# Attention and mixture of experts on one core: the order of side work and scatters in the first attention stage

## The chip, the cores and the metric

One core of a Trainium2 chip runs the whole program. The metric is the device time in microseconds (us), the median of several runs. The core has a matrix engine (TensorE, in the profile PE), a vector engine (VectorE, DVE), a scalar engine (ScalarE, ACT), GpSimd (POOL) and a queue engine (SyncE, SP) that only issues transfers. Each engine works through its own instructions in the order in which they are written, and they meet at semaphores: a signal is a counter that one instruction raises and another waits for.

## What is computed

The input x has 4 x 1024 rows of 128 columns. The rows are normalised, and from them come rotary attention with 16 heads of 8 columns, and a mixture of 8 experts of which each row uses two. Both are added to x.

```python
def reference(...):
    def _L0_attn_ref(x, Wq, Wk, Wv):
        q, k, v = heads(x @ Wq.T), heads(x @ Wk.T), heads(x @ Wv.T)
        q = q * cos + _rotate_half_interleaved(q) * sin
        k = k * cos + _rotate_half_interleaved(k) * sin
        attn = jax.nn.softmax(jnp.einsum('bhnd,bhmd->bhnm', q, k) * D ** (-0.5), axis=-1)
        return jnp.einsum('bhnm,bhmd->bhnd', attn, v).transpose(0, 2, 1, 3).reshape(B, N, C)

    def _L0_ffn_ref(x, w1, b1, w2, b2, w3, b3, gate_w, gate_b):
        gate_weights = jax.nn.softmax(x @ gate_w + gate_b, axis=-1)
        topk_vals, topk_idx = jax.lax.top_k(gate_weights, TOP_K)
        h = jax.nn.gelu(jnp.einsum('bse,neh->bsnh', x, w1) + b1, approximate=False)
        h = jax.nn.gelu(jnp.einsum('bsnh,nhk->bsnk', h, w2) + b2, approximate=False)
        expert_out = jnp.einsum('bsnh,nhe->bsne', h, w3) + b3
        ...
    xn = _layernorm(x, axis=-1)
    return x + _L0_attn_ref(xn, ...) + _L0_ffn_ref(xn, ...)
```

## The kernel before, in words

**Three stages.** Attention is cut into 16 steps, one for a batch and four heads. Steps 0 to 8 are the first stage, then all experts run (39 slot tiles of 256 rows, in `Fori` loops), and steps 9 to 15 are the last stage. The experts have to wait until every row has been sorted into its slot, and this sorting, with much else, is done beside the first stage.

**A block.** A step has 16 blocks: two halves of the queries, times eight tiles of 128 keys. This text numbers the blocks of the first stage through, 0 to 143, so block n is block n mod 16 of step n div 16. TensorE's list for block n is: the scores of block n + 1 (line 1236, four matmuls, one a head), then the block's job if it has one, then the values of block n (line 1251). ScalarE takes two exponentials a block (line 624, 128x1024 each). Scores of the next block need the exponentials of the last one out of PSUM, and values need the exponentials of their own block.

**Jobs.** All jobs go through one PSUM bank (`aux_ps`): TensorE raises `aux_done`, VectorE reads the bank and raises `aux_read`, and the next job waits for that. `plan_jobs` lays down the block of each job by hand. The jobs of interest are `plain` g, part (line 1199, half of the projection of a key or query piece g; pieces 4 to 15 are made here), `turn` (line 1260, one each half step), `count` (lines 1207 and 1208), `norm` of a pair of pieces (line 1173: two matmuls over the squares of pieces 2p and 2p + 1, for a bound on the scores) and `bound`.

**A piece.** After both halves of `plain` g, VectorE has written a cosine and a sine part (lines 824 and 828), SP exchanges odd and even partitions of the latter by two transfers (`exchange_rows`, line 374), and in the block that `JOINS` names the piece is joined: VectorE adds (line 836), and POOL runs `rotate`, `low_part` and `square` (lines 481, 490, 492 and 500). Even pieces and odd pieces have a semaphore each (`sq_made0`, `sq_made1` for the squares, and likewise the others). SP stores the piece to HBM (`store_parts`, line 326, 1 MB) after POOL is done with line 492, at a place in its list some blocks behind the join. SP's list also has the loads of keys and queries of the next step (line 339), and in it nothing overtakes.

**Routing and scatter.** VectorE sorts the rows into slots in 19 small pieces, `route(0)` to `route(18)`. The last but two writes `slot_i` and raises `routed` to 1, the last writes `expert_i` and raises it to 2. POOL then scatters the 32 row tiles to HBM, two indirect transfers a tile (line 523), at the blocks of `plan_scatter`; the scatter of block n also waits until TensorE has done the values of block n. POOL's scatters and its share of the joins are one list, in the order of blocks. In the last stage POOL gathers the expert outputs, five tiles a step (line 562), and VectorE adds them (line 1069).

## Time and profile before

| | us |
|---|---|
| median of 3 runs | 659.24 (658.75 to 659.26) |
| the profiled execution | 658.75 |
| its span, from the first to the last instruction | 657.0 |
| before the first exponential | 24.3 |
| first stage, blocks 0 to 143 | 24.3 to 307.7 |
| experts | 307.7 to 446.7 |
| last stage's exponentials | 446.7 to 648.8 |

So 1.75 us lie around the span, and the median is 0.49 us above the profiled execution. In the views a row gives a start, a length, the engine and line, what is written and read, a count, and in brackets the idle time before it with what ended it.

### The profile page before, as it was taken

The page shows a single profiled execution, that of the slowest core. Times are in us where ns is not written, and L with a number is a line of the kernel's source. Part 1 is how long each engine was busy: PE and PEld are TensorE (multiplying, and loading weights), DVE is VectorE, ACT ScalarE, POOL GpSimd, SP SyncE. Part 2 cuts the span into 40 slices and gives each one's busy share as a digit, 9 for nine tenths or more (in the row PEclk, how much of TensorE's full clock was granted, in tenths as well). Part 3 has the DMA queues.
Part 4 walks back from the last instruction along what each step waited for, and adds up shares of the span by engine and source line. Part 5 has one row for each costly group of instructions (what it writes and reads, how often), then busy time and mean ns, then how long its engine had stood idle before and what let it go on. Part 6 is the DMA issues. An engine that isn't in the chain of part 4 may idle for free.

```text
span 657.0 us, 12779 instructions
## 1 busy us (share of the span) xinstructions
PE 608.7 (93%) x4240; PEld 267.3 (41%) x4240; DVE 237.9 (36%) x696; ACT 557.5 (85%) x625; POOL 216.9 (33%) x235
## 2 busy tenths in 40 slices
PE   8899999989898988888999999999999999999995
PEld 6323332222222222223888888883222222222221
DVE  5665235574232222113555555550122021212304
ACT  3799999999999999998554555559999999999995
POOL 2610003153677767641122122123333323333210
PEclk9999999999999999999999999999999999999999
DMA  7645502442345444774233333311212121121204
GB/s 221 188 166 186 199 33 73 161 152 97 137 143 202 159 151 149 244 236 105 65 72 79 73 72 79 73 56 32 76 54 66 43 70 56 56 67 62 64 17 131
DMA packets 86121, 71.71 MB, mean 109 GB/s; under 512 B 47680, under 2 KB 61792, under 8 KB 86080
## 3 DMA queue, kind: packets, MB, share of 16 engines
q1 hardware_dynamic: 79392, 56.92, 28.7%
q0 software_dynamic: 5968, 13.51, 6.1%
q10 hardware_dynamic: 720, 0.71, 0.5%
q8 instruction: 27, 0.44, 0.3%
q14 instruction: 14, 0.11, 0.0%
HBM read 33.51 MB, written 33.42 MB: 102 GB/s over the span
## 4 chain that ended last, share of the span: by engine, by line
PE 54%; ACT 27%; issue 15%; DVE 2%; ACTq 1%; DMA 1%; SPq 0%; DVEq 0%
ACT probs L660 15%; PE ps L1251 12%; ACT probs L624 11%; PE ps L1274 10%; PE ps L1236 6%; PE ps L1284 5%; PE ps L1267 5%; PE ps L1359 4%; PE ps L1343 3%; PE ps L1199 2%; PE ps L1163 2%; PE ps L1260 1%; PE ps L1157 1%; PE ps L1173 1%; DVE o_sb L840 1%
## 5 line engine op out<-in xcount | busy, mean ns | idle before, releaser
L624 ACT ACTIVATE probs<-ps 128x1024 f32<-128x1024 f32 x288 | 272.2, 1037 | 12.9 <-PE ps L1236 8.7
L660 ACT ACTIVATE probs<-ps 128x1536 f32<-128x1536 f32 (+1 forms) x154 | 201.9, 1449 | 0.2 <-issue 0.2
L1251 PE MATMUL ps<-probs,v_st 128*32 128x512 f32 x1152 | 157.4, 604 | 20.7 <-ACT probs L624 12.2
L641 ACT ACTIVATE work<-ps,work 128x256 f32<-128x256 f32 x156 | 70.7, 474 | 65.7 <-PE ps L1274 65.2
L1359 PE MATMUL ps<-probs,v_st 128*32 128x512 f32 x896 | 119.2, 604 | 1.8 <-DVE v_st L766 1.2
L562 POOL DMA_INDIRECT work<-slots_y_d,slot_i x64 | 60.4, 944 | 121.4 <-PE ps L1359 78.1
L1343 PE MATMUL ps<-q_st,k_st 32*128 32x512 f32 x448 | 77.5, 495 | 11.1 <-ACT probs L660 10.8
L523 POOL DMA_INDIRECT slots_x_d<-xn_all,slot_i x64 | 62.2, 973 | 54.8 <-PE ps L1251 42.0
L1236 PEld LDWEIGHTS ps<-q_st,k_st 32*128 32x128 f32 x576 | 27.8, 181 | 127.7 <-ACT probs L624 94.8
L1236 PE MATMUL ps<-q_st,k_st 32*128 32x512 f32 x576 | 72.8, 495 | 5.7 <-ACT probs L624 3.7
L1343 PEld LDWEIGHTS ps<-q_st,k_st 32*128 32x128 f32 x448 | 29.0, 181 | 115.5 <-ACT probs L660 102.6
L1274 PE MATMUL ps<-work 128*128 128x256 f32 x312 | 73.9, 380 | 0.1
L545 POOL DMA_DIRECT2D slots_y_d<-work x39 | 27.9, 714 | 121.8 <-DVE work L988 117.3
L840 DVE COPY o_sb<-ps 128x512 f32<-128x512 f32 x32 | 22.1, 691 | 103.4 <-PE ps L1359 62.3
L1274 PEld LDWEIGHTS ps<-work 128*128 128x128 f32 x312 | 56.3, 190 | 6.4 <-ACT work L641 0.3
L481 POOL TENSOR_TENSOR work<-work 128x512 f32<-128x512 f32 x15 | 19.3, 1288 | 92.7 <-DMA work<-work 81.2
L1251 PEld LDWEIGHTS ps<-probs,v_st 128*32 128x32 f32 x1152 | 24.4, 108 | 62.0 <-ACT probs L624 42.0
L846 DVE RECIPROCAL o_rec<-ps 128x16 f32<-128x16 f32 x32 | 8.2, 257 | 99.8 <-PE ps L1260 94.1
L1284 PE MATMUL ps<-work 128*128 128x128 f32 x312 | 41.2, 275 | 0.2 <-issue 0.2
L1284 PEld LDWEIGHTS ps<-work 128*128 128x128 f32 x312 | 38.3, 191 | 5.0 <-issue 0.5
L1267 PE MATMUL ps<-work 128*128 128x256 f32 x156 | 40.1, 380 | 0.0
L1267 PEld LDWEIGHTS ps<-work 128*128 128x128 f32 x156 | 29.6, 190 | 4.8 <-issue 0.8
(152 smaller groups left out, 437.9 us busy)
## 6 DMA issues: line engine op xcount, KB each, us to landing
k_d<-parts SPq DMA_DIRECT2D x8, 1024.0 KB
q_d<-parts SPq DMA_DIRECT2D x8, 1024.0 KB
q_st<-q_d SPq DMA_DIRECT2D x30, 256.0 KB
k_st<-k_d SPq DMA_DIRECT2D x30, 256.0 KB
slots_x_d<-parts SPq DMA_DIRECT2D x5, 1024.0 KB, 7.0
work<-slots_x_d SPq DMA_DIRECT2D x80, 64.0 KB, 2.2
slots_y_d<-work POOLq DMA_DIRECT2D x39, 128.0 KB, 2.2
work<-work SPq DMA_DIRECT2D x24, 128.0 KB
```

Source lines behind the costliest of these rows:

```text
L523: nc.gpsimd.indirect_dma_start(out=slots_x_d, out_offset=bass.IndirectOffsetOnAxis(ap=slot_i[:, c, i:i + 1].bitcast(U32), axis=0), in_=xn_ ...
L562: nc.gpsimd.indirect_dma_start(out=gath[:, GATHER * c + k, :], out_offset=None, in_=slots_y_d, in_offset=bass.IndirectOffsetOnAxis(ap=slot ...
L624: nc.scalar.activation(probs[:, j % PROB_RING, 2 * pair:2 * pair + 2, :], score_slot(j, pair).rearrange("p (h n) -> p h n", h=2), ACT.Exp, ...
L641: ins = nc.scalar.activation(dst[:, par, k, :], src[k][:, 0:ST], ACT.Gelu, bias=b12_st[:, par, n, k:k + 1])
L660: nc.scalar.activation(group_probs(phase, g)[:, 0:size, :], group_slot(g)[:, 0:size * HALF].rearrange("p (h n) -> p h n", n=HALF), ACT.Exp ...
L1236: ins = nc.tensor.matmul(score_slot(j, h // 2)[:, (h % 2) * HALF:(h % 2 + 1) * HALF], k_st[32 * h:32 * h + ROWS, mt * P:(mt + 1) * P], q_s ...
L1251: ins = nc.tensor.matmul(o_ps[32 * h:32 * h + 32, :], v_st[:, mt, h, :], probs[:, j % PROB_RING, h, :], start=(mt == 0), stop=(mt == MT - 1))
L1267: nc.tensor.matmul(h1_ps[m][:, 0:ST], w1_sb[:, par, m * P:(m + 1) * P], xsT[:, par, :], start=True, stop=True).then_inc(S["l1_done"], 1)
L1274: ins = nc.tensor.matmul(h2_ps[m][:, 0:ST], w2_sb[:, par, k, m * P:(m + 1) * P], h1[:, par, k, :], start=(k == 0), stop=(k == 1))
L1284: ins = nc.tensor.matmul(y_ps[par][:, m * C:(m + 1) * C], h2[:, par, k, m * P:(m + 1) * P], w3_sb[:, par, k, :], start=(k == 0), stop=(k = ...
L1343: ins = nc.tensor.matmul(group_slot(g)[:, n * HALF:(n + 1) * HALF], k_st[32 * h:32 * h + ROWS, mt * P:(mt + 1) * P], q_st[32 * h:32 * h + ...
L1359: ins = nc.tensor.matmul(o_ps[32 * h:32 * h + 32, :], v_st[:, mt, h, :], group_probs(phase, half * HALF_GROUPS + g)[:, n, :], start=(mt == ...
```

## The change

The numbers in `plan_jobs` and `plan_scatter` move, and with them instructions of TensorE, VectorE, POOL and SP. No instruction is added or taken away, and up to block 40 nothing moves.

- The pieces 8 to 15: joins at blocks 70, 77, 84, 91, 98, 105, 112, 119 before, and 69, 75, 81, 88, 94, 101, 107, 113 now. A join stood 4 blocks behind its second `plain` (3 for piece 9), and stands 3 behind it now. The norms 4 to 7 move from blocks 82, 95, 109, 123 to 79, 92, 106, 117.
- `count` moves from block 52 to 58, the first half of `plain` 7 from 53 to 52, and the 19 routing pieces from blocks 35 to 67 to blocks 35 to 70. `route(16)` stood in block 64 and stands in 68, `route(18)` stood in 67 and stands in 70.
- The scatters stood at blocks 66, 68, then 72, 74, 76 and so on (three a join) up to 137. Now they stand at 68, 70, 72, 74, 76, 78 and so on up to 132. The first waits for `routed` at 2 where it waited for 1.
- `score_bound` moves from block 126 to 122 and `bound` from 130 to 124. SP's stores stand two blocks behind their join and not three, and the first loads of scattered rows (line 363) at block 137 and not 138. The gathers of the last stage wait for blocks three earlier.

```diff
--- before.py
+++ after.py
@@ -55,7 +55,6 @@
 WARM = 10
 WARM_AGAIN = 4
 WARM_LATE = (3, 1)
-FIRST_JOIN, JOIN_EVERY = 70, 7
 
 
 def heads_of(g):
@@ -90,8 +89,8 @@
 def plan_jobs():
 
     turns = {BLOCKS * t + MT + 1 for t in range(SPLIT)} | {BLOCKS * t + 1 for t in range(1, SPLIT)}
-    fixed = {0: ("values", 0, 2), 7: ("norm", 0), 16: ("norm", 1), 50: ("norm", 2), 62: ("norm", 3), 52: ("count",),
-             BLOCKS * 8 + 2: ("bound",)}
+    fixed = {0: ("values", 0, 2), 7: ("norm", 0), 16: ("norm", 1), 50: ("norm", 2), 62: ("norm", 3), 58: ("count",),
+             BLOCKS * 7 + 12: ("bound",)}
     joins = {}
 
     def place(job, n):
@@ -104,14 +103,14 @@
             place(("rows", b, half), places[half])
         for k in range(BT // 2):
             place(("values", b, k), places[2 + k])
-    for g, places in enumerate(((36, 38, 41), (39, 42, 45), (46, 51, 54), (53, 55, 58)), 4):
+    for g, places in enumerate(((36, 38, 41), (39, 42, 45), (46, 51, 54), (52, 55, 58)), 4):
         for part in range(2):
             place(("plain", g, part), places[part])
         joins[places[2]] = g
+    n = 63
     for g in range(8, 16):
-        n = FIRST_JOIN + JOIN_EVERY * (g - 8)
-        place(("plain", g, 0), n - 6)
-        place(("plain", g, 1), n - 4)
+        n = place(("plain", g, 0), n)
+        n = place(("plain", g, 1), n + 3) + 3
         joins[n] = g
         if g % 2:
             place(("norm", g // 2), n + 4)
@@ -126,16 +125,19 @@
 JOBS, JOINS = plan_jobs()
 AUX = {job: n for n, job in enumerate([JOBS[p] for p in sorted(JOBS)] + [("turn", SPLIT - 1, 1)])}
 ROUTE_EXP = (2, 5)
-ROUTE = {divmod(block, BLOCKS): n for n, block in enumerate((35, 40, 41, 43, 44, 47, 48, 49, 50, 54, 56, 57, 59, 60, 61, 63, 64, 66, 67))}
+ROUTE = {divmod(block, BLOCKS): n for n, block in enumerate((35, 40, 43, 44, 47, 49, 50, 53, 56, 59, 60, 61, 63, 64, 66, 67, 68, 69, 70))}
 
 
 def plan_scatter():
 
-    places = [FIRST_JOIN - 4, FIRST_JOIN - 2]
-    for k in range(STEPS // 2):
-        places += [FIRST_JOIN + JOIN_EVERY * k + n for n in (2, 4, 6)]
-    places += [places[-1] + 2 * n for n in range(1, TILES - len(places) + 1)]
-    return {n: i for i, n in enumerate(places)}
+    joins = [t * BLOCKS + j for t, j in JOINS]
+    starts, n = {}, max(t * BLOCKS + j for t, j in ROUTE) - 2
+    for i in range(TILES):
+        while n in joins or n in starts:
+            n += 1
+        starts[n] = i
+        n += 2
+    return starts
 
 
 EXPERT_LOADS = tuple(BLOCKS * (SPLIT - 2) + n for n in (11, 13, 15, 18, 19, 20, 21, 22))
@@ -399,7 +401,7 @@
                         sp.wait_ge(S["scores_done"], t * UNITS + 2 * j)
                         sp.dma_start(slots_x_d[r * 8 * ST:(r + 1) * 8 * ST, :].rearrange("(p a j) c -> p a (j c)", p=P, a=4),
                                      parts[:, :, 3, :].bitcast(F32)).then_inc(S["x_zeroed"], 16)
-                    g = JOINS.get(divmod(t * BLOCKS + j - 3, BLOCKS))
+                    g = JOINS.get(divmod(t * BLOCKS + j - 2, BLOCKS))
                     if g is not None:
                         store_parts(g)
                     job = JOBS.get((t, j), ("none",))
@@ -417,7 +419,7 @@
                     if t * BLOCKS + j in EXPERT_LOADS:
                         sp.wait_ge(S["scores_done"], t * UNITS + 2 * j)
                         load_expert(EXPERT_LOADS.index(t * BLOCKS + j))
-                    if (t, j) == (SPLIT - 1, MT + 2):
+                    if (t, j) == (SPLIT - 1, MT + 1):
                         sp.wait_ge(S["aux_read"], AUX[("bound",)] + 1)
                         sp.wait_ge(S["x_scattered"], 16 * 2 * TILES)
                         for n in range(2):
@@ -525,7 +527,7 @@
                         in_=xn_all[:, i, :], in_offset=None).then_inc(S["x_scattered"], 16)
 
             starts = plan_scatter()
-            assert max(starts) <= (SPLIT - 1) * BLOCKS + MT + 2
+            assert max(starts) <= (SPLIT - 1) * BLOCKS + MT + 1
             for t in range(SPLIT):
                 for j in range(BLOCKS):
                     if (t, j) in JOINS:
@@ -536,7 +538,7 @@
                     if i is not None:
                         if i == 0:
                             pool.wait_ge(S["x_zeroed"], 16 * (SLOT_ROOM // 8))
-                            pool.wait_ge(S["routed"], 1)
+                            pool.wait_ge(S["routed"], 2)
                         block_done(t * BLOCKS + j)
                         scatter(i)
 
@@ -557,7 +559,7 @@
                 if i >= 1:
                     pool.wait_ge(S["combined"], i)
                 for k in range(min(GATHER, TILES - GATHER * i)):
-                    block_done((SPLIT + i) * BLOCKS + 3 * k)
+                    block_done((SPLIT + i) * BLOCKS + 3 * k - 3)
                     for c in range(2):
                         nc.gpsimd.indirect_dma_start(
                             out=gath[:, GATHER * c + k, :], out_offset=None, in_=slots_y_d,
@@ -1030,7 +1032,7 @@
                         stage_back(n, n, e, True)
                     if (t, j) in ROUTE:
                         route(ROUTE[(t, j)])
-                    elif (t, j) == (7, 14):
+                    elif (t, j) == (7, 10):
                         score_bound()
             for n in range(2):
                 turn_rows(n, n, 0, True)
```

**POOL, from the square of piece 7 to the rotation of piece 8.** Line 481 is `rotate`, 490 and 492 are `low_part`, 500 is `square`, 523 is a scatter. In the changed file the same lines are 483, 492, 494, 502 and 525. Before:

```order
L500 TENSOR_TENSOR squares<-work 128x512 [waits aux_done,rot_made1]
L523 DMA slots_x_d<-xn_all,slot_i 10240x128 [waits pv_done,routed,x_zeroed]
L523 DMA slots_x_d<-xn_all,slot_i 10240x128
L523 DMA slots_x_d<-xn_all,slot_i 10240x128 [waits pv_done]
L523 DMA slots_x_d<-xn_all,slot_i 10240x128
L481 TENSOR_TENSOR work<-work 128x512 [waits sq_made0,exchanged0,again_made0,lo_made0]
L490 TENSOR_TENSOR parts<-work,parts 128x512 [waits parts_stored0,hi_made0,rot_made0]
```

Now:

```order
L502 TENSOR_TENSOR squares<-work 128x512 [waits aux_done,rot_made1]
L525 DMA slots_x_d<-xn_all,slot_i 10240x128 [waits pv_done,routed,x_zeroed]
L525 DMA slots_x_d<-xn_all,slot_i 10240x128
L483 TENSOR_TENSOR work<-work 128x512 [waits sq_made0,exchanged0,again_made0,lo_made0]
L492 TENSOR_TENSOR parts<-work,parts 128x512 [waits parts_stored0,hi_made0,rot_made0]
```

One tile is scattered ahead of the join of piece 8 and not two, and the join stands behind the wait for `routed`. The next join has three tiles ahead of it in both.

**VectorE, from the writing of `slot_i` to that of `expert_i`.** Lines 824 and 828 read a `plain` out of PSUM, 836 joins a piece, 846 and 848 serve a `turn`. Before:

```order
L921 CAST slot_i<-rs 128x64 [waits dve_chain]
L846 RECIPROCAL o_rec<-ps 128x16 [waits aux_done]
L848 TENSOR_TENSOR attn_all<-ps,o_rec 128x128 [waits norm_chain]
L824 TENSOR_TENSOR work<-ps,work 128x256 [waits rot_made0,hi_made0,aux_done,aux_read]
L828 SCALAR_TENSOR_TENSOR work<-ps,work 128x256 [waits sq_made0,again_made0,lo_made0]
L923 TENSOR_TENSOR rcmp<-r8,cst 128x320
L924 TENSOR_REDUCE rt<-rcmp 128x40 [waits dve_chain]
L926 TENSOR_SCALAR expert_i<-rt 128x40 [waits dve_chain]
L836 TENSOR_TENSOR parts<-work 128x512 [waits parts_stored0,exchanged0,routed]
```

Now:

```order
L923 CAST slot_i<-rs 128x64 [waits dve_chain]
L826 TENSOR_TENSOR work<-ps,work 128x256 [waits hi_made1,rot_made1,aux_done]
L830 SCALAR_TENSOR_TENSOR work<-ps,work 128x256 [waits sq_made1,again_made1,lo_made1]
L838 TENSOR_TENSOR parts<-work 128x512 [waits parts_stored0,exchanged0]
L925 TENSOR_TENSOR rcmp<-r8,cst 128x320
L926 TENSOR_REDUCE rt<-rcmp 128x40 [waits dve_chain]
L928 TENSOR_SCALAR expert_i<-rt 128x40 [waits dve_chain]
L842 COPY o_sb<-ps 128x512 [waits pv_done,routed]
```

The reading of the first half of piece 9 (block 69) and the join of piece 8 now stand ahead of the last two routing pieces.

**SyncE, around the loads for step 5 (block 80).** Line 326 (now 328) stores a piece, 374 (376) exchanges, 339 (341) loads keys or queries. Before, from the exchange of piece 9:

```order
L374 DMA work<-work 64x512 [waits hi_made1,rot_made1,aux_read]
L374 DMA work<-work 64x512
L339 DMA k_st<-k_d 128x512 [waits scores_done] x2
L339 DMA q_st<-q_d 128x512
L326 DMA q_d<-parts 512x1x512 [waits lo_made1,again_made1,hi_made1]
L374 DMA work<-work 64x512 [waits hi_made0,rot_made0,aux_read]
```

Now:

```order
L376 DMA work<-work 64x512 [waits hi_made1,rot_made1,aux_read]
L376 DMA work<-work 64x512
L341 DMA k_st<-k_d 128x512 [waits scores_done]
L328 DMA q_d<-parts 512x1x512 [waits lo_made1,again_made1,hi_made1]
L376 DMA work<-work 64x512 [waits hi_made0,rot_made0,aux_read]
L376 DMA work<-work 64x512
L341 DMA k_st<-k_d 128x512 [waits scores_done]
L341 DMA q_st<-q_d 128x512
```

The store of piece 9, which waits for POOL, and the exchange of piece 10 have moved ahead of the second key load and the query load.

## Rows read from the trace of the kernel before

**Rows 1.** The page, part 5: engine, line, count | busy, mean ns | idle.

```profile
L624 ACT ACTIVATE probs<-ps 128x1024 f32<-128x1024 f32 x288 | 272.2, 1037 | 12.9 <-PE ps L1236 8.7
```

**Rows 2.** Windows of step 4, step 8 and last stage: length, then busy time of engines.

```profile
151.44:182.17 30.73, 27.89 (x212) 7.80 (x204) 9.76 (x26) 30.16 (x32) 17.93 (x18) 1.00 0.34 118
277.60:307.67 30.07, 25.22 (x204) 6.71 (x204) 6.75 (x24) 29.88 (x33) 11.15 (x12) 1.00 0.67 190
446.70:648.80 202.10, 189.12 (x1393) 53.07 (x1390) 40.73 (x120) 201.88 (x155) 61.15 (x65) 1.00 0.19 56
```

**Rows 3.** Timeline of ScalarE: start, length, what, count, idle before.

```profile
202.83 13.20 ACT L624 ACTIVATE probs<-ps 128x1024 f32<-128x1024 f32 x14 [1.13 <-PE ps L1236]
...
244.51 26.75 ACT L624 ACTIVATE probs<-ps 128x1024 f32<-128x1024 f32 x28 [1.19 <-PE ps L1236]
272.07 35.60 ACT L624 ACTIVATE probs<-ps 128x1024 f32<-128x1024 f32 x38 [0.80 <-PE ps L1236]
```

**Rows 4.** Timeline of POOL around the first scatters and the join of piece 8.

```profile
157.68 1.19 POOL L523 DMA_INDIRECT slots_x_d<-xn_all,slot_i  x1 [11.48 <-PE ps L1251]
159.17 0.97 POOL L523 DMA_INDIRECT slots_x_d<-xn_all,slot_i  x1 [0.30 <-issue]
...
162.86 1.30 POOL L481 TENSOR_TENSOR work<-work 128x512 f32<-128x512 f32 x1
...
166.03 1.04 POOL L500 TENSOR_TENSOR squares<-work 128x512 f32<-128x512 f32 x1
...
196.71 1.03 POOL L523 DMA_INDIRECT slots_x_d<-xn_all,slot_i  x1 [0.16 <-issue]
198.04 0.96 POOL L523 DMA_INDIRECT slots_x_d<-xn_all,slot_i  x1 [0.30 <-issue]
```

**Rows 5.** Timeline of VectorE: the last routing pieces, join 8, a `plain`.

```profile
158.50 0.48 DVE L923 TENSOR_TENSOR rcmp<-r,cst 128x320 f32<-128x320 f32 x1
...
159.54 0.18 DVE L926 TENSOR_SCALAR expert_i<-rt 128x40 int32<-128x40 f32 x1
161.32 0.69 DVE L836 TENSOR_TENSOR parts<-work 128x512 fp32r<-128x512 f32 x1 [1.60 <-DMA work<-work]
167.12 0.42 DVE L824 TENSOR_TENSOR work<-ps,work 128x256 f32<-128x256 f32 x1 [5.11 <-PE ps L1199]
```

**Rows 6.** Timeline of TensorE: scores of blocks 70, 80, 83, norm 4, scores of 84.

```profile
162.27 0.51 PE L1236 MATMUL ps<-q_st,k_st 32*128 32x512 f32 x4
...
181.55 0.51 PE L1236 MATMUL ps<-q_st,k_st 32*128 32x512 f32 x4
...
187.33 0.51 PE L1236 MATMUL ps<-q_st,k_st 32*128 32x512 f32 x4
187.77 0.62 PE L1173 MATMUL ps<-squares,head_r 128*32 128x512 f32 x2
...
188.22 0.60 PE L1173 MATMUL ps<-squares,head_r 128*32 128x512 f32 x2
...
189.61 0.51 PE L1236 MATMUL ps<-q_st,k_st 32*128 32x512 f32 x4
```

**Rows 7.** Timeline of SyncE: a key load, store 9, exchange 10.

```profile
180.06 0.33 SPq L339 DMA_DIRECT2D k_st<-k_d  x1
...
181.48 0.55 SPq L326 DMA_DIRECT2D q_d<-parts  x1
185.20 1.12 SPq L374 DMA_DIRECT2D work<-work  x2
```

**Rows 8.** The page, part 6: issues, KB each, us to landing.

```profile
slots_x_d<-parts SPq DMA_DIRECT2D x5, 1024.0 KB, 7.0
```

**Rows 9.** Timeline of VectorE around join 6, then of TensorE at block 56.

```profile
133.05 1.64 DVE L836 TENSOR_TENSOR parts<-work 128x512 fp32r<-128x512 f32 x1
134.61 2.12 DVE L897 TENSOR_TENSOR_SCAN rt<-rt 128x32 f32<-128x32 f32 x4
...
138.26 1.07 PE L1251 MATMUL ps<-probs,v_st 128*32 128x512 f32 x8 [0.64 <-DVE o_sb L840]
```

## The prediction

> **What bounds the kernel now.** I began with the costliest groups. The exponentials of the first stage keep ScalarE busy for 272.2 us, with 12.9 us idle before them, most of it ended by TensorE's scores [rows 1]. The windows by step say the same: in step 4 ScalarE is busy 30.16 of 30.73 us, in step 8 29.88 of 30.07, and in the last stage 201.88 of 202.10 [rows 2]. So ScalarE sets the pace, and TensorE is close behind it in the first stage: from the scores of block 70 to those of block 80 pass 19.28 us, 1.93 a block, and a block with a norm takes 189.61 - 187.33 = 2.28 [rows 6]. A block has no slack there, and whatever holds TensorE up for long in the first stage is lost by ScalarE too. In the last stage only 0.2 us can be won.
>
> This tells what to ask of a change that only moves work: where does TensorE come to a job whose input is not ready? VectorE is busy 9.76 us of step 4 and POOL 17.93 [rows 2], so both have room on the average, but POOL's list is strictly in order, and one entry that waits holds all behind it. So I followed POOL's list block by block.
>
> **The change, part by part.** Nothing is added or removed, so every cost is a wait that comes or goes.
>
> *The wait for `routed` at 2.* The first scatter stands in block 68, but the last routing piece stands on VectorE behind the reading of piece 9's first half (block 69) and the join of piece 8. TensorE starts that projection some 0.44 us after the scores of block 70, as it starts norm 4 behind the scores of block 83 [rows 6], at 162.27 + 0.44 = 162.7. VectorE comes to it at about 163.4 (a guess at projection plus signal, 0.7 us). Lines 824 and 828 take about 0.4 each, less some overlap, to 164.2; the add of the join takes 0.69, to 164.9; the last two routing pieces take from 158.50 to 159.72, 1.22 us, to 166.1 [rows 5]. So POOL starts its first scatter at about 166.2. With the wait at 1 it could have started when the values of block 68 are done, about when the scores of block 70 start, 162.4. The wait costs POOL 3.8 us.
>
> *POOL's chain from there.* The first tile takes from 157.68 to 160.14, 2.46 us. A join takes from 162.86 to 167.07, 4.21 us. Of the tiles behind a join the first takes 0.16 + 1.03 + 0.30 + 0.96 = 2.45 us and each other twice 0.96 + 0.30, 2.52 [rows 4]. In the change there are one tile, join 8, three tiles, join 9: 166.2 + 2.46 = 168.7; + 4.21 = 172.9; + 2.45 + 5.04 = 180.4; + 4.21 = 184.6. The third tile's block, 74, is over by 162.27 + 6 x 1.93 = 173.8, so POOL works without a break. The square of piece 9 is ready at 184.6.
>
> *Norm 4.* It now stands in block 79, behind the scores of block 80, which start at 181.55. Its first matmul, over piece 8, can start at 182.0 as piece 8 is ready since 172.9. The second, over piece 9, would start 0.45 later, as 188.22 stands behind 187.77 [rows 6], at 182.4, and waits to 184.7. That is 2.2 us (2.3 less rounding) of TensorE, with the values of block 79 and the scores of block 81 behind it, and ScalarE has only the two exponentials of block 80 to go on with, which it has in a block anyway. I take all of it as lost: **+2.2**. The ends: without the wait for `routed` the same chain ends at 180.8, before TensorE comes, so 0; with 1 us more on POOL's chain (a late exchange, below) 3.3.
>
> *The later joins.* A join and three tiles are 4.21 + 7.49 = 11.7 us of POOL, and the new distance of joins is 44 blocks for seven, 6.3 blocks or 12.1 us at 1.93. POOL gains 0.4 us a join and catches up slowly. Norm 5 needs piece 11: 184.6 + 2 x 11.7 = 208.0, while TensorE gets to block 92's norm at 181.55 + 2.2 + 13 x 1.93 + 0.9 = 209.7. It does not wait; norms 6 and 7 have more room. Cost 0; if POOL lost 2 us more on the way, 1.
>
> *Routing and count.* Before, the join of piece 6 took 1.64 us on VectorE and four scans 2.12, and then in block 56 TensorE waited 0.64 us for VectorE's copy of its output [rows 9]. The scans now stand in block 59, with no copy close behind. TensorE wins 0.64, of which ScalarE sees perhaps half: **-0.3** (0 to -0.6). `count` costs TensorE the same in block 58 as in 52; VectorE has written the masks two blocks ahead: 0.
>
> *Projections moved.* Step 4 has five halves of `plain` and takes 0.66 us more than step 8, which has none [rows 2], so some 0.13 a half. Their number does not change. How two jobs add up when they stand 2 or 3 blocks apart I can't tell: 0, with 0.3 either way.
>
> *SyncE, gathers, bound, first slot loads.* Store 8 waits for POOL's line 492, done at 171.9 (172.9 less the square's 1.04), and store 9 for the same at 183.6. Behind store 9 now stand exchange 10 and the loads of keys and queries that went out at 180.06 [rows 7]; the keys are wanted by the scores of block 84, at 189.61 + 2.2 = 191.8. I take 0 and price the other end under the rivals. The gathers feed VectorE in the last stage, where ScalarE's 201.88 of 202.10 us hide them [rows 2]: 0, at best 0.2. `bound` and the loads of line 363 have nobody waiting at either place: 0.
>
> **A page weighed.** The exclusive lock first: VectorE's add of join 6 took 1.64 us beside POOL's rotation, that of join 8, beside no POOL work but scatters, 0.69 [rows 5, 9]. The Trainium skill (SBUF — State Buffer, section "SBUF: two separate sides") says that VectorE and GpSimd share a port pair as an exclusive lock for the whole instruction. By it the new join 8 stays at 0.69, as POOL then stands at `routed`; if it did collide, `routed` would come 0.95 us later and the stall be 3.2.
>
> **The sum.** 658.75 + 2.2 - 0.3 = 660.65 us for an execution like the profiled one. The median of the three is 0.49 above it, so 661.1.
>
> **Rivals.**
>
> 1. *The transfers behind the stores come late.* Store 8 goes out at 172.0, exchange 9 about 1.2 later, and join 9 needs it; before, exchange 10 went out 3.7 us behind store 9 [rows 7]. A transfer of 1 MB has landed after 7.0 us [rows 8]. If the exchange has to follow it, it lands at about 181.5 and join 9 starts 1.1 late. Likewise store 9 at 183.7 would land at 190.7, and the keys, with exchange 10 ahead of them, at about 193, 1.2 us after block 84 wants them. Both: 661.1 + 2.3 = 663.4. For it: the shorter distances. Against it: the 7.0 is of the zeros stored to the slots, and I have no row of a piece's landing. The Trainium skill (DMA: Bandwidth & Descriptors, "HWDGE ordering") has each DMA engine consume descriptors in ring order, which speaks for this rival.
> 2. *No stall at norm 4.* If VectorE gets to `expert_i` before block 69 or POOL's tiles are shorter when they have no gaps, the chain ends before 182.4: 658.9. Against it: the rows of POOL have the 0.30 us between the transfers of a tile even when it is behind.
> 3. *The late signals go away, on the faster side.* ScalarE has gaps of 1.13, 1.19 and 0.80 us at 202.83, 244.51 and 272.07 [rows 3]. A norm explains some 0.34 of each of the last two; 2.4 us have no cause that I found. They may hang on what stands at these places, and that has moved. Without them and without a stall 656.5; it decides if two of three go and norm 4 waits less than 1 us. With the stall 658.7.
> 4. *The change doesn't do what it says.* It puts work earlier, but the first scatter can only start later than before (166.2 against 157.7). This is in the forecast already.
>
> **How the numbers follow.** A measurement of this kernel can tell about 0.2%, 1.3 us, from no change: 657.9 to 660.6 is the same. Forecast 0.50, of its own range 659.9 to 662.4; 0.37 of it slower, 0.13 the same. Rival 1 0.15, slower. Rival 2 0.18, the same. Rival 3 0.07 with the stall, the same, and 0.10 without, faster. Faster 0.10, same 0.38, slower 0.52. The range 658.0 to 663.5 leaves out rival 3's faster case and the far end of rival 1.
>
> **What would show it.** Right: in the changed trace POOL's first scatter starts near 166, the square of piece 9 ends near 184.6, TensorE's second norm matmul stands over 2 us behind the first, with a gap of 2 to 3 us on ScalarE near 185 and none like it later in the stage; 0.64 us at block 56 are gone. Wrong: the first scatter near 162, or no gap there; a gap at block 84 speaks for rival 1; equal step times but no gaps at 203, 245 and 272 for rival 3.

## The result and the profile after

The changed kernel takes **678.87 us** (median of 4 runs, 676.42 to 682.82) beside 659.25 us (658.75 to 659.51) for the kernel before on the same chip: a ratio of 1.0304, 95% interval 1.0254 to 1.0354. It is slower by 19.6 us, where 1.9 us were forecast, and lies far outside the range of 658.0 to 663.5 us. The profiled execution took 679.48 us, with a span of 677.8 us.

In the changed file all lines of the engines' functions stand two lower than before: L626 is the exponential of the first stage (L624 before), L1238 the scores, L1253 the values, L525 the scatter, L564 the gather. First the page, part 5, which answers to [rows 1]:

```profile
L626 ACT ACTIVATE probs<-ps 128x1024 f32<-128x1024 f32 x288 | 272.9, 1035 | 30.2 <-PE ps L1238 15.4
L662 ACT ACTIVATE probs<-ps 128x1536 f32<-128x1536 f32 (+1 forms) x154 | 202.2, 1449 | 2.3 <-PE ps L1345 1.9
```

ScalarE's work is unchanged (272.9 us for 272.2), but its idle time in the first stage grew from 12.9 to 30.2 us, and in the last stage 2.3 us stand where ScalarE had hardly waited at all. The windows of after for steps 4 to 8 (each begins about half a microsecond ahead of the step's first exponential, which changes no length) and for the last stage. The columns are as in [rows 2]: window and length, busy time and count of TensorE's matmuls, its weight loads, VectorE, ScalarE and GpSimd, then the granted clock of TensorE, the share of the DMA engines and GB/s:

```profile
150.98:184.49 33.51, 28.86 (x216) 8.31 (x216) 14.14 (x36) 30.17 (x33) 14.83 (x15) 1.00 0.28 95
184.49:223.71 39.22, 33.67 (x222) 9.26 (x222) 9.42 (x23) 30.69 (x33) 28.34 (x29) 0.91 0.47 159
223.71:258.62 34.91, 30.34 (x218) 8.49 (x218) 9.39 (x22) 30.36 (x33) 25.01 (x26) 0.95 0.43 150
258.62:295.37 36.75, 29.49 (x216) 7.74 (x216) 5.52 (x17) 29.93 (x33) 21.00 (x23) 0.91 0.51 162
295.37:325.43 30.06, 25.18 (x200) 6.40 (x200) 5.61 (x18) 29.87 (x33) 6.33 (x7) 1.00 0.59 161
464.99:669.58 204.59, 190.44 (x1393) 53.18 (x1390) 40.73 (x120) 202.24 (x155) 61.15 (x65) 0.99 0.18 56
```

Before, steps 4 to 8 took 30.73, 31.92, 32.25, 31.26 and 30.07 us from first exponential to first exponential. So the loss lies in steps 4 to 7, with 18.2 us, and in the last stage, with 2.5. Step 8, which has few scatters left, is as fast as before. The clock column says more: in steps 5 to 7 TensorE did not have its full clock all the time. Before it was 1.00 there.

Where does ScalarE wait? Its timeline in steps 4 and 5 of after, which answers to [rows 3]:

```profile
169.17 9.75 ACT L626 ACTIVATE probs<-ps 128x1024 f32<-128x1024 f32 x10
180.27 1.02 ACT L626 ACTIVATE probs<-ps 128x1024 f32<-128x1024 f32 x1 [1.35 <-remote]
...
188.38 3.92 ACT L626 ACTIVATE probs<-ps 128x1024 f32<-128x1024 f32 x4 [1.41 <-PE ps L1238]
194.59 5.77 ACT L626 ACTIVATE probs<-ps 128x1024 f32<-128x1024 f32 x6 [2.30 <-remote]
201.19 4.03 ACT L626 ACTIVATE probs<-ps 128x1024 f32<-128x1024 f32 x4 [0.83 <-PE ps L1238]
206.97 3.93 ACT L626 ACTIVATE probs<-ps 128x1024 f32<-128x1024 f32 x4 [1.75 <-remote]
212.22 3.96 ACT L626 ACTIVATE probs<-ps 128x1024 f32<-128x1024 f32 x4 [1.31 <-PE ps L1238]
```

Only one gap of this list, 1.41 us at 188.38, is the forecast wait at norm 4. It is smaller than forecast, as TensorE itself came late: its scores ahead of the norm began at 184.36 instead of 181.55, and the square of piece 9 was ready at 185.87. For several others the profile names no releaser but "remote": no instruction that it knows ended just then. TensorE's own timeline shows that its work was done long before the exponential at 180.27 began:

```profile
178.05 0.51 PE L1238 MATMUL ps<-q_st,k_st 32*128 32x512 f32 x4
178.97 1.07 PE L1253 MATMUL ps<-probs,v_st 128*32 128x512 f32 x8 [0.41 <-issue]
181.34 0.51 PE L1238 MATMUL ps<-q_st,k_st 32*128 32x512 f32 x4 [1.31 <-issue]
```

The scores were written at 178.56, and ScalarE, which had been idle from 178.92, began to read them at 180.27. The increments of TensorE's semaphores in the trace say the same: those for these scores stand at 180.17 and 181.58, 1.6 and 3.0 us late. In other places late ones follow each other closely although their instructions did not, as if they had been held and let go together: four stand at 265.04, 265.08, 265.12 and 265.18, for instructions that ended at 262.20, 262.63, 262.63 and 263.22. Between 160 and 300 us, 34 of the 191 recorded increments of TensorE stand over 0.3 us behind the end of their instruction. The 181 of VectorE, ScalarE and GpSimd stand 0.01 us behind theirs, every one. Beside it GpSimd's timeline at the same time, which answers to [rows 4]:

```profile
167.47 1.18 POOL L525 DMA_INDIRECT slots_x_d<-xn_all,slot_i  x1 [20.80 <-PE ps L1253]
...
169.95 1.30 POOL L483 TENSOR_TENSOR work<-work 128x512 f32<-128x512 f32 x1
...
174.32 1.03 POOL L525 DMA_INDIRECT slots_x_d<-xn_all,slot_i  x1 [0.16 <-PE ps L1253]
175.66 0.96 POOL L525 DMA_INDIRECT slots_x_d<-xn_all,slot_i  x1 [0.31 <-issue]
...
180.71 0.96 POOL L525 DMA_INDIRECT slots_x_d<-xn_all,slot_i  x1 [0.31 <-issue]
181.69 1.28 POOL L483 TENSOR_TENSOR work<-work 128x512 f32<-128x512 f32 x1
...
184.84 1.03 POOL L502 TENSOR_TENSOR squares<-work 128x512 f32<-128x512 f32 x1
```

From 174.32 to 181.67 GpSimd issues six indirect transfers with 0.3 us between them. After has six such rows of six among the scatters (from 174.3, 186.0, 198.1, 227.9, 256.5 and 269.6 us), two of four, and one of six among the gathers at 468.0. Before had three of four and otherwise pairs. The gaps stand in and right behind these rows. (The first row names TensorE's values as what ended the wait of 20.80 us, but those of block 68 were done by 163; what came last was `expert_i`, at 166.52.) Then the clock: a window around 199 us, and one around 209:

```profile
197.70:201.10 3.40, 3.30 (x17) 0.70 (x17) 0.00 (x0) 2.60 (x3) 2.63 (x4) 0.50 0.85 316
...
207.90:211.30 3.40, 3.25 (x14) 0.99 (x14) 1.26 (x3) 2.95 (x4) 0.00 (x0) 0.50 0.00 0
```

The granted clock is 0.50, that is 1.2 GHz, in both; ahead of each TensorE had stood idle while ScalarE waited 2.30 and 1.75 us for late signals. At this clock TensorE no longer keeps up, and the gaps of 0.83 and 1.31 us follow, now with TensorE's scores as the plain releaser.

### The profile page after: what moved, and what is told of

It is laid out like the page before. It is cut to its first block, busy times and chain, and to the rows that moved or that the text cites. A ratio compares the mean times of both kernels' runs of the same rounds, so it can differ in the third digit from the quotient of the medians.

```text
span 677.8 us, 12780 instructions
## 1 busy us (share of the span) xinstructions
PE 619.3 (91%) x4240; PEld 269.1 (40%) x4240; DVE 235.8 (35%) x696; ACT 558.5 (82%) x625; POOL 217.6 (32%) x235
## 3 DMA queue, kind: packets, MB, share of 16 engines
q0 software_dynamic: 5968, 13.51, 6.0%
## 4 chain that ended last, share of the span: by engine, by line
PE 55%; ACT 23%; issue 15%; DVE 2%; POOL 1%; another core or an unknown queue 1%; ACTq 1%; DMA 1%; POOLq 0%; SPq 0%; DVEq 0%
ACT probs L662 13%; PE ps L1253 13%; ACT probs L626 10%; PE ps L1276 10%; PE ps L1238 6%; PE ps L1361 6%; PE ps L1286 5%; PE ps L1269 5%; PE ps L1345 4%; PE ps L1201 2%; PE ps L1165 1%; PE ps L1159 1%; PE ps L1262 1%; PE ps L1175 1%
## 5 line engine op out<-in xcount | busy, mean ns | idle before, releaser
L626 ACT ACTIVATE probs<-ps 128x1024 f32<-128x1024 f32 x288 | 272.9, 1035 | 30.2 <-PE ps L1238 15.4
L1253 PE MATMUL ps<-probs,v_st 128*32 128x512 f32 x1152 | 162.3, 620 | 21.2 <-ACT probs L626 11.0
L1361 PE MATMUL ps<-probs,v_st 128*32 128x512 f32 x896 | 120.0, 609 | 0.6 <-ACT probs L662 0.6
L564 POOL DMA_INDIRECT work<-slots_y_d,slot_i x64 | 60.4, 944 | 118.6 <-PE ps L1361 64.8
L1345 PE MATMUL ps<-q_st,k_st 32*128 32x512 f32 x448 | 77.8, 499 | 13.5 <-ACT probs L662 11.2
L1238 PE MATMUL ps<-q_st,k_st 32*128 32x512 f32 x576 | 74.7, 507 | 14.5 <-ACT probs L626 11.5
L1238 PEld LDWEIGHTS ps<-q_st,k_st 32*128 32x128 f32 x576 | 28.3, 185 | 140.8 <-ACT probs L626 105.4
L525 POOL DMA_INDIRECT slots_x_d<-xn_all,slot_i x64 | 62.5, 977 | 53.3 <-PE ps L1253 37.6
L1253 PEld LDWEIGHTS ps<-probs,v_st 128*32 128x32 f32 x1152 | 24.6, 109 | 64.0 <-ACT probs L626 38.1
```

The costliest lines, as they stand in the source:

```text
L525: nc.gpsimd.indirect_dma_start(out=slots_x_d, out_offset=bass.IndirectOffsetOnAxis(ap=slot_i[:, c, i:i + 1].bitcast(U32), axis=0), in_=xn_ ...
L564: nc.gpsimd.indirect_dma_start(out=gath[:, GATHER * c + k, :], out_offset=None, in_=slots_y_d, in_offset=bass.IndirectOffsetOnAxis(ap=slot ...
L626: nc.scalar.activation(probs[:, j % PROB_RING, 2 * pair:2 * pair + 2, :], score_slot(j, pair).rearrange("p (h n) -> p h n", h=2), ACT.Exp, ...
L1238: ins = nc.tensor.matmul(score_slot(j, h // 2)[:, (h % 2) * HALF:(h % 2 + 1) * HALF], k_st[32 * h:32 * h + ROWS, mt * P:(mt + 1) * P], q_s ...
L1253: ins = nc.tensor.matmul(o_ps[32 * h:32 * h + 32, :], v_st[:, mt, h, :], probs[:, j % PROB_RING, h, :], start=(mt == 0), stop=(mt == MT - 1))
L1345: ins = nc.tensor.matmul(group_slot(g)[:, n * HALF:(n + 1) * HALF], k_st[32 * h:32 * h + ROWS, mt * P:(mt + 1) * P], q_st[32 * h:32 * h + ...
```

## Experiments

Two stories were open: that the change's own order costs more than forecast (the wait for `routed`, late joins, late transfers on SyncE), or that the late signals, which the prediction had met as three gaps without a cause, come from indirect transfers in a row. The expectations call the theories by letters and say which is which.

**The wait for `routed`, alone.**

```diff
-                            pool.wait_ge(S["routed"], 2)
+                            pool.wait_ge(S["routed"], 1)
```

> The changed kernel, with the first scatter waiting for routed at 1 as in the kernel before. Theory A (POOL issuing indirect transfers back to back, 6 in a row, makes TensorE's signals arrive late): POOL is 3.8 us less behind, so fewer or shorter rows of 6; norm 4 no longer waits for the square of piece 9. POOL's list stays nearly full (11.7 us of work for 12.1), so I expect some rows of 4 to 6 left and 662 to 672 us. Theory B (the wait alone costs all through norm 4 and what follows): 659 to 660. Theory C (the dense joins and exchanges behind stores cost, whatever POOL does): 675 to 680.

Measured 677.65 us (677.05 to 682.3), ratio to before 1.0307 (1.0268 to 1.0345). The time is the one that theory C had, and above what theory A had; it is the runs below that tell the two apart. The wait is no large part of the loss. GpSimd's first scatter did start earlier (162.14 for 167.47), but its rows of six remained, from 169.7, 197.3, 226.2 and 255.3, and gaps of 3.37, 1.96, 2.66 and 2.44 us stood at them.

**Rows of six in the kernel before, and nothing else of the change.**

```diff
-        places += [FIRST_JOIN + JOIN_EVERY * k + n for n in (2, 4, 6)]
+        places += [FIRST_JOIN + JOIN_EVERY * k + n for n in (1, 2, 3)]
```

> The kernel before, with the three tiles of each join placed 1, 2 and 3 blocks behind it and not 2, 4 and 6. Nothing else moves: POOL issues its six indirect transfers in one row without gaps behind each join, and has idle time ahead of the next. Theory A: TensorE's signals come late once or twice per row, 1 to 3 us each, and its clock falls now and then, as in the changed kernel: 668 to 680 us with gaps on ScalarE right behind each row. Theories B and C: no job waits for these tiles, so 659 to 660.

Measured 685.58 us (684.11 to 686.66), ratio 1.0405 (1.0383 to 1.0427). One edit of three numbers costs more than the whole change, and more than theory A had expected. The trace has eight rows of six, and behind or in each ScalarE waits. The page's line of exponentials, ScalarE's timeline, and TensorE's beside its first long gap:

```profile
L624 ACT ACTIVATE probs<-ps 128x1024 f32<-128x1024 f32 x288 | 272.7, 1036 | 38.7 <-remote 18.4
```

```profile
175.27 5.63 ACT L624 ACTIVATE probs<-ps 128x1024 f32<-128x1024 f32 x6 [2.69 <-remote]
...
191.70 3.77 ACT L624 ACTIVATE probs<-ps 128x1024 f32<-128x1024 f32 x4 [2.29 <-remote]
...
208.26 1.94 ACT L624 ACTIVATE probs<-ps 128x1024 f32<-128x1024 f32 x2 [2.63 <-remote]
211.56 1.94 ACT L624 ACTIVATE probs<-ps 128x1024 f32<-128x1024 f32 x2 [1.36 <-PE ps L1236]
```

```profile
172.04 0.51 PE L1236 MATMUL ps<-q_st,k_st 32*128 32x512 f32 x4
...
176.35 0.51 PE L1236 MATMUL ps<-q_st,k_st 32*128 32x512 f32 x4 [2.17 <-ACT probs L624]
```

The scores at 172.04 were done at 172.55 and read at 175.27; the row of six ran from 167.3 to 174.6.

**The change with its gathers at their old blocks.**

```diff
-                    block_done((SPLIT + i) * BLOCKS + 3 * k - 3)
+                    block_done((SPLIT + i) * BLOCKS + 3 * k)
```

> The changed kernel with the gathers of the last stage at their old blocks. Theory A: the row of six gathers at 468 us goes, and with it the gaps of 0.77 and 1.15 us on ScalarE in the last stage: 2 to 2.5 us less than the changed kernel. If the gathers have nothing to do with these gaps: the same as the changed kernel.

Measured 675.23 us (673.25 to 677.9), ratio 1.026 (1.0235 to 1.0285). By the medians that is 3.6 us less than the change, but the runs of each of the two spread over 5 to 6 us. In the traces the last stage's exponentials take 202.25 us for 204.59, so 2.3 us are shown. The start of the last stage, first in after, then here:

```profile
467.65 8.16 ACT L662 ACTIVATE probs<-ps 128x1536 f32<-128x1536 f32 x6
476.58 6.65 ACT L662 ACTIVATE probs<-ps 128x1536 f32<-128x1536 f32 x5 [0.77 <-PE ps L1345]
484.37 2.79 ACT L662 ACTIVATE probs<-ps 128x1536 f32<-128x1536 f32 x2 [1.15 <-PE ps L1345]
```

```profile
461.10 19.85 ACT L662 ACTIVATE probs<-ps 128x1536 f32<-128x1536 f32 x15
```

In after, the block that the first gathers waited for is over when they come, so three pairs fall together into a row of six (468.0 to 475.3 us). The signal is late here too: TensorE's increment for scores that ended at 475.11 stands at 476.55. The granted clock was 0.50 from 481.0 to 484.4, so the gap of 1.15 us that ended at 484.37 is one of the slow clock.

**The change without its scatters.** The 64 transfers are left out (the experts work on zeros, and what waited for the scatters waits for the zeroing of the slots), the gathers are the change's.

```diff
-                        scatter(i)
```

> The changed kernel without the 64 scatter transfers; the loads of slot rows wait for the zeroing instead, and the experts compute on zeros, in the same time. The scatters alone are left out. Theory A: the gaps of the first stage go, ScalarE's first stage takes about 283 us or less as in the kernel before, total 658 to 662 (the row of gathers, 2 us, is still there). Theory C: the joins alone bring the gaps: over 670.

Measured 659.02 us (657.3 to 660.58), ratio 1.0001 (0.9989 to 1.0014). All long gaps of steps 4 to 7 are gone. So is the wait at norm 4, though join 8 still stands behind `routed` at 2: with no scatter ahead of it, join 8 begins at 166.17 and the square of piece 9 is ready at 180.47. The row of six gathers is still there, and so are its gaps (a third, of 1.14 us, ends at 464.64):

```profile
447.02 1.03 POOL L563 DMA_INDIRECT work<-slots_y_d,slot_i  x1 [1.73 <-DMA slots_y_d<-work]
...
453.39 0.94 POOL L563 DMA_INDIRECT work<-slots_y_d,slot_i  x1 [0.30 <-issue]
```

```profile
444.00 10.82 ACT L661 ACTIVATE probs<-ps 128x1536 f32<-128x1536 f32 x8
455.68 5.22 ACT L661 ACTIVATE probs<-ps 128x1536 f32<-128x1536 f32 x4 [0.85 <-PE ps L1344]
462.05 1.45 ACT L661 ACTIVATE probs<-ps 128x1536 f32<-128x1536 f32 x1 [1.15 <-PE ps L1344]
```

That leaves the question what it is in such a row: any transfer that GpSimd issues, the bytes, or the indirect form.

**Rows of six of ordinary transfers.** To the edit of three numbers above comes:

```diff
-                    nc.gpsimd.indirect_dma_start(
-                        out=slots_x_d, out_offset=bass.IndirectOffsetOnAxis(ap=slot_i[:, c, i:i + 1].bitcast(U32), axis=0),
-                        in_=xn_all[:, i, :], in_offset=None).then_inc(S["x_scattered"], 16)
+                    pool.dma_start(slots_x_d[(2 * i + c) * P:(2 * i + c + 1) * P, :],
+                                   xn_all[:, i, :]).then_inc(S["x_scattered"], 16)
```

> The kernel before with its 64 scatter transfers issued in rows of six behind each join (as in the run of before with rows, which took 685.6 us), but each is an ordinary transfer of the same 128 rows of 1 KB that GpSimd issues, with no indices: the rows go to fixed places of slots_x_d, so the expert layers work on other tokens and the output is not the reference's. Theory D (it is the indirect transfer, for which GpSimd itself makes 128 descriptors from indices, that delays TensorE's signals): the rows of six cost nothing, no gap of over 1 us in the ScalarE's exponentials between 165 and 300 us, the clock stays at full there, and the time is 656 to 660 us. Theory E (any transfer that GpSimd issues in quick succession, or the data that it moves over the DMA engines while TensorE works, does it): gaps of 2 to 3 us behind each row remain and the time is 678 to 686 us.

Measured 656.05 us (655.93 to 656.19), ratio 0.9955 (0.9939 to 0.997). The same bytes go through the same software queue (5,968 packets and 13.51 MB in part 3 of both pages) at the same places of the list, and cost nothing. (A row of tokens is 128 float32 values, 512 bytes, and not the 1 KB of the expectation.)

```profile
181.00 3.36 POOL L523 DMA_DIRECT2D slots_x_d<-xn_all  x6
```

```profile
169.27 20.35 ACT L623 ACTIVATE probs<-ps 128x1024 f32<-128x1024 f32 x21
189.95 24.89 ACT L623 ACTIVATE probs<-ps 128x1024 f32<-128x1024 f32 x26 [0.33 <-PE ps L1235]
```

The 0.33 us are the norms, as in a later row at 242.48. (Line numbers differ by one or two from kernel to kernel, as the edits move them.) The three gaps of [rows 3] are gone too, so they were the same effect; steps 5 to 7 are 0.92, 0.84 and 0.67 us shorter than before, 2.4 us together. One thing differs beside the form: an ordinary transfer holds GpSimd for 0.55 us and an indirect one for 0.97, so six of them last 3.4 us and not 7.3 (and where they run ahead of the blocks the row breaks up: five rows of six are left of eight). Whether ordinary transfers for 7 us without a pause would hold the signals too, no run here shows.

**Rows of six, each transfer with half its rows.** The edit of three numbers, and `slot_i[0:64, ...]` and `xn_all[0:64, i, :]` in the scatter.

> The kernel before with its scatter transfers in rows of six behind each join (685.6 us), each transfer with only the first 64 of its 128 token rows: the second half of the tokens never reaches the experts, so the output is not the reference's. If the delay of TensorE's signals grows with the number of rows that are written (descriptors made, or bytes moved), a row of six holds as much as three full transfers did, GpSimd's time for one should fall from 0.97 to 0.5 to 0.7 us, the gaps (2.2 to 3.3 us in the run with full transfers) fall below 1 us or vanish, and the time is 658 to 664 us. If it grows with the number of indirect instructions, each whatever its size, the gaps stay at 2 us and more and the time is 675 to 686 us.

Measured 689.8 us (686.93 to 691.55), ratio 1.0476 (1.0455 to 1.0497). Half the bytes and half the indices relieve nothing: one transfer holds GpSimd for 0.90 us instead of 0.97, they follow each other a little faster, and the gaps are as long (3.40 us at 175.5, up to 4.13 at 281.6). So the bytes and the indices are not what counts. The number of indirect instructions in close succession is, or the time for which they hold GpSimd, which hardly fell; the software queue's packets stayed at 5,968 as well.

**Each transfer of a tile behind a block of its own.**

```diff
-        places += [FIRST_JOIN + JOIN_EVERY * k + n for n in (2, 4, 6)]
+        places += [FIRST_JOIN + JOIN_EVERY * k + n for n in (1, 3, 5)]
...
-                        scatter(i)
+                        scatter(i, (0,))
+                    i = after.get(t * BLOCKS + j)
+                    if i is not None:
+                        block_done(t * BLOCKS + j)
+                        scatter(i, (1,))
```

> The kernel before with the two transfers of a tile set apart: the first waits for its own block (join +1, +3, +5) and the second for the block after it, so GpSimd issues one transfer a block of 1.7 us wherever it isn't catching up behind a join. The same transfers, the same results. If only rows without a pause delay TensorE's signals, the two gaps of before that stand behind rows of four (1.19 us at 244 us, 0.80 us at 272 us) and the one at 203 us (1.13 us) go: 655.5 to 657.5 us, faster than before by 0.2 to 0.5%. If GpSimd is still busy with its join when the first blocks pass, and catches up in a row of four or more, those gaps stay or grow: 658.5 to 664 us. If the number of transfers counts and not their spacing: 659 us.

Measured 657.44 us (657.09 to 660.79), ratio 0.9977 (0.995 to 1.0005): likely faster than before, but not by more than the interval. Behind a join GpSimd is late and catches up, so five rows of four arose, and behind one of them (238.7 to 243.5 us) stands a gap, 1.17 us, as before; the other four passed without. A row of four costs at times, a row of six did each time in these traces.

**Transfers inside the join.** On top of that edit, the two transfers of the first tile behind a join stand between the join's own steps:

```diff
                         rotate(JOINS[(t, j)])
+                        if i is not None:
+                            scatter(i, (0,))
                         low_part(JOINS[(t, j)])
+                        if i is not None:
+                            scatter(i, (1,))
                         square(JOINS[(t, j)])
```

> The kernel before with the scatter transfers kept apart from one another: the two of the first tile behind a join stand inside the join's arithmetic (one behind the rotation's sum, one behind the low parts), and the other tiles' transfers wait each for a block of its own. The same transfers, the same results. If rows of indirect transfers are what costs, no row is longer than three, the gaps of before at 203, 244 and 272 us (1.13, 1.19 and 0.80 us) vanish as they did with ordinary transfers (656.1 us), and the time is 655.5 to 656.8 us: faster than before by 0.3 to 0.5%. If the join's later end (by two transfers, 2.4 us) makes a norm block of TensorE wait, or an indirect transfer costs the same wherever it stands: 658 to 662 us.

Measured 656.67 us (655.87 to 656.92), ratio 0.9956 (0.9941 to 0.9972), with the results of the kernel before: the fastest complete version of this study, 22 us faster than the change. GpSimd and ScalarE in it:

```profile
164.03 1.28 POOL L481 TENSOR_TENSOR work<-work 128x512 f32<-128x512 f32 x1
165.59 0.98 POOL L523 DMA_INDIRECT slots_x_d<-xn_all,slot_i  x1 [0.28 <-POOL work L481]
...
168.59 1.00 POOL L523 DMA_INDIRECT slots_x_d<-xn_all,slot_i  x1 [0.17 <-issue]
```

```profile
169.02 21.27 ACT L635 ACTIVATE probs<-ps 128x1024 f32<-128x1024 f32 x22
190.63 24.88 ACT L635 ACTIVATE probs<-ps 128x1024 f32<-128x1024 f32 x26 [0.34 <-PE ps L1247]
```

It has the same 64 indirect transfers as the kernel before, none of them in a row of more than two, and no late signal. It comes within 0.6 us of the version with ordinary transfers.

**The change with transfers kept apart in the same way**, and with the old gathers.

> The change with its gathers at their old blocks and its scatter transfers kept apart in the same way (two inside each join, the others one a block). The same results as the reference. If rows of indirect transfers were all that made the change slower, this is near the kernel before, 656 to 661 us, since GpSimd has 6 blocks instead of 7 for a join and its transfers and must catch up in places; if the order of joins itself costs, 665 to 675 us.

Measured 665.99 us (664.84 to 666.45), ratio 1.0096 (1.0078 to 1.0115), inside the second range that was expected, that of the order of joins. With 6 to 7 blocks for a join and its transfers GpSimd still ran in rows of four at six places, and the transfers inside the joins made join 9 late, which the shorter distance of the joins no longer hides: TensorE's norm 4 waited 3.57 us for the square of piece 9, and ScalarE had a gap of 6.73 us that ended at 192.1. Part of this gap is the clock: it was at 0.50 from 187.8 to 191.2, behind a wait of TensorE for GpSimd's square, with no late signal in it. What helps the kernel before doesn't help the change.

**The forecast's own terms, with the effect taken away.** The change with old gathers and ordinary transfers, as above.

> The change with its gathers at their old blocks, and with every scatter transfer issued by GpSimd as an ordinary transfer of the same 128 rows to a fixed place (so the experts work on other tokens and the output is not the reference's). What is left of the change is the earlier joins, plain moves, routing and count, and the order and waits of GpSimd. If the forecast's own terms were right (2.2 us for the wait of norm 4 for GpSimd, 0.3 us won by the count), it takes 2 us more than the kernel before with such transfers, which took 656.1 us: 657.5 to 658.7 us, and a gap of 1 to 2 us stands near 188 us. If these terms are worth nothing and all of the loss was the delay of TensorE's signals by indirect transfers in a row: 655.4 to 656.4 us, with no gap over 0.8 us between 160 and 320 us.

Measured 658.36 us (657.69 to 660.75), ratio 0.9994 (0.9982 to 1.0006). Now a wait at norm 4 stands alone:

```profile
169.16 15.43 ACT L625 ACTIVATE probs<-ps 128x1024 f32<-128x1024 f32 x16
186.71 25.11 ACT L625 ACTIVATE probs<-ps 128x1024 f32<-128x1024 f32 x26 [2.12 <-PE ps L1237]
```

```profile
182.45 1.05 PE L1174 MATMUL ps<-squares,head_r 128*32 128x512 f32 x2
184.25 0.62 PE L1174 MATMUL ps<-squares,head_r 128*32 128x512 f32 x1 [0.75 <-POOL squares L502]
```

But GpSimd did not come to join 9 through an unbroken chain, as the forecast had it. It was done with its scatters at 175.91 and stood idle until the exchange for piece 9 had landed:

```profile
172.67 3.24 POOL L525 DMA_DIRECT2D slots_x_d<-xn_all  x6
179.60 1.68 POOL L483 TENSOR_TENSOR work<-work 128x512 f32<-128x512 f32 x1 [3.70 <-DMA work<-work]
```

**And with the first scatter waiting for `routed` at 1.** The same kernel with the edit of the first experiment. (`routed` at 1 means that `slot_i` holds the slots of all 32 tiles, not of the first 10 as the expectation says.)

> The change with its old gathers and with ordinary scatter transfers to fixed places (658.4 us, output not the reference's), and the first scatter waits for the first 10 tiles' slots (routed 1, at 162.1 us in the run with that wait) instead of for all 32. If the change's wait for routed 2 is what makes norm 4 late (GpSimd's join 8 begins 5 us later, its low parts and so SyncE's store and the exchange for join 9 with it), join 8 begins near 163.2 us, the 2.12 us gap of the exponentials at 186.7 us goes, and the time is 655.9 to 656.7 us. If norm 4 is late because the change leaves join 9 only six blocks behind join 8, the gap stays at 1.5 to 2.1 us and the time at 657.8 to 658.5 us.

Measured 656.51 us (656.14 to 656.76), ratio 0.9962 (0.995 to 0.9974). The gap is 0.33 us, and 1.85 us are won. So with ordinary transfers the wait for `routed` costs nearly the forecast sum, but by another way. VectorE's join of piece 9 begins at 176.41 here, and with the wait at 2 at 179.46:

```profile
179.46 0.69 DVE L837 TENSOR_TENSOR parts<-work 128x512 fp32r<-128x512 f32 x1 [3.18 <-DMA work<-work]
```

With the wait at 2 the exchange for piece 9 was what VectorE and GpSimd waited for: join 8's low parts come late, SyncE stores piece 8 late (at 171.78 instead of 167.79), and the exchange stands behind that store.

## Why the prediction was wrong, step by step

- **The step that failed** is that moved transfers of GpSimd were priced by nothing but their own end. In POOL's chain the prediction found that "POOL works without a break" from tile to tile and put no price on it, and of the gathers it said "0, at best 0.2". The chain's times were close, but that unbroken chain is itself the cost. Ordinary instead of indirect scatters take 16.9 us off the change with old gathers (675.23 - 658.36), and the early gathers cost 2.3 us in the traces, 3.6 by the medians (678.87 - 675.23), where 0.2 was to be won at best. I looked at GpSimd's transfers only for when they end, not for what they do to others meanwhile.
- **Rival 3** had the right object and the wrong sign. It took the 2.4 us of [rows 3] for something that could only go away. They were the small dose of the effect: before they stood behind [rows 4]'s transfers at 196.7 to 201.7 us, four within 5.0 us, and behind rows of four that end at 243.4 and 271.1. The prediction held these rows side by side and did not ask what stood on the other engines just ahead of each gap. Had it done so, the change's packing of transfers (every two blocks, GpSimd late after each join) would have been a rival on the slow side with a price per row.
- **The first scatter**: 167.47 for 166.2 us; the square of piece 9 ended at 185.87 for 184.6, both 1.3 late. VectorE wrote `expert_i` at 166.52 for 166.1, and the first scatter began 0.95 us behind that, which the sum had left out. The step that put the wait at VectorE's routing behind join 8 holds.
- **Join 8's add**: 0.68 us in after, as forecast, with GpSimd at rest. With the first scatter waiting for `routed` at 1 it took 2.14 us, beside GpSimd's rotation of the same piece.
- **Norm 4**: +2.2 forecast. In after GpSimd's chain ran as worked out (join 9 at 181.69, right behind the sixth transfer), but TensorE came late itself, and the gap of 1.41 us less 0.33 for the norm leaves 1.1. With ordinary transfers the wait is 1.85 by the medians of the last two kernels, and 2.12 less 0.33 as a gap. There GpSimd's chain had ended long before, and the exchange of piece 9 was what it waited for. So that the two sizes agree (1.85 for 2.2) is in part luck: no run shows 2.2 us by the way that was worked out.
- **Rival 1**, first half: in after, the store of piece 8 went out at 173.22, the two exchanges from 174.55, and VectorE's add of join 9 came at 181.15, after 4.87 us idle; the rival had 181.5 for the landing, of which its text works out 172.0 + 7.0 = 179.0 and not the rest. In after this cost nothing, as GpSimd was busy with its own transfers until 181.67. With ordinary transfers it is the whole wait. The Trainium skill (DMA: Bandwidth & Descriptors, section "HWDGE ordering") says that each DMA engine takes its descriptors in ring order, and these times agree: with ordinary transfers store 8 landed at 176.94 and the two exchanges behind it at 178.61 and 179.44. The rival's second half (keys late at block 84) can't be read in after under the late signals; without them no gap stands there.
- **Later joins** 0: with ordinary transfers no gap is over 0.34 us after norm 4, so yes.
- **Routing and count** -0.3: step 3 took 31.95 for 32.12 us, so 0.17 was won; the rest was too small to be seen. The kernel that has all of the change but gathers, wait and indirect form (656.51) is 0.5 us slower than before with ordinary transfers (656.05), within what the runs can tell.
- **The chances**: slower had 0.52 and came out, but what it rested on explains 1 to 2 us of the 19.6; that the sign was right is mostly luck. The medians of the runs lead in steps from the one kernel to the other: 3.6 (row of gathers) + 16.9 (form of the scatters) + 1.85 (wait) - 2.7 (656.51 less 659.25: the kernel before's own late signals, 2.4, and what the moves win) = 19.6. They add up by the way they are taken, so the sum itself proves nothing; the traces beside it do.

How the 16.9 us divide between waiting for signals and the lower clock is not settled: the clock is low for (1 - 0.91) x 39.22 / 0.5 = 7.1 us of step 5, 3.5 of step 6 and 6.6 of step 7, each time behind pauses of TensorE (1.80, 1.71 and 2.57 us, and two of 0.9), and no run held the one without the other. Nor do the runs say where inside the chip TensorE's signals are held.

## What to carry to other kernels

Price a transfer that is moved by what it is packed with, not only by its own wait: a list that is moved forward by blocks turns into a burst wherever its engine comes late. When gaps of 1 us have no cause, line up what every other engine did just ahead of each, above all indirect transfers on GpSimd. A sum that comes out near its forecast is still to be checked for the way it came about. Where such transfers are needed, put the engine's own arithmetic or a wait for a block between them; here that won 2.3 us, while letting them run together cost 27.

## What the runs showed of the hardware

- Six indirect transfers of GpSimd with 0.3 us between them (7.3 us a row) held back TensorE's semaphore increments in every such row of scatters, the worst of a row by 1.2 to 4.1 us, while those of VectorE, ScalarE and GpSimd stood 0.01 us behind their instructions. Rows of four did it at times (gaps of 0.8 to 1.3 us). Behind pairs with pauses of over 1 us between them it was seen once, with a gap of 0.75 us (at 288.40, in the change with the wait at 1), and in the kernel with its transfers inside the joins never.
- It does not go by size: 64 instead of 128 indices a transfer gave 689.8 us beside 685.6. Ordinary transfers of the same bytes, each 0.55 us of GpSimd and not 0.97, gave 656.1. The Trainium skill (DMA: Bandwidth & Descriptors, section "SWDGE vs HWDGE vs iDMA") has GpSimd's software write the descriptors of both kinds; the same 5,968 packets of that queue stand in both pages, so this path alone is not what holds the signals.
- The granted clock fell to 0.50 (1.2 GHz) behind such gaps (in the kernel with rows of six: gap of 2.69 us to 175.27, TensorE idle for 2.17, clock low from 178.5). A plain wait did the same: TensorE's 3.57 us for the square of piece 9, with the clock low from 187.8. It stayed full behind the gap of 2.12 us at norm 4, in which TensorE itself was idle for 0.75 at a stretch.
